# Reordering gathers, combines and row maxima in the opening of a second attention layer

### Which function is being tuned?

```python
x = x + _L0_xcond_ref(_layernorm(x), ctx_1024, ctx_1024, condB_tau[:, None], fside_BxS2_0, ...)
x = x + _L0_ffn_ref(_layernorm(x), ...)   # sum over k of w[t, k] * expert_out[t, k], plus a shared expert
x = x + _L1_xcond_ref(_layernorm(x), ctx_1024, ctx_1024, condB_tau[:, None], fside_BxS2_0, ...)
x = x + _L1_ffn_ref(_layernorm(x), ...)
return x
```

### What does the change do?

VectorE's work lists for item 0 of the second attention spread the combines of items 2 and 3 over all four steps, with MAX ahead in most of them. On GpSimd, the last four gathers of item 3 now stand behind the normalising of item 2, where they stood ahead of it. In item 0's third step the fifth gather of item 4 now stands ahead of the normalising of item 3, as it does for the later items.

```diff
-                OPENING_WORK = ((("MAX", 0), ("C0", 2), ("C1", 2), ("C2", 2)),
-                                (("C3", 2), ("MOM", 2), ("MAX", 0), ("C0", 3), ("C1", 3)),
-                                (("C2", 3), ("MAX", 0), ("C3", 3), ("MOM", 3)),
-                                (("MAX", 0),))
+                OPENING_WORK = ((("MAX", 0), ("C0", 2), ("C1", 2)),
+                                (("C2", 2), ("MAX", 0), ("C3", 2), ("MOM", 2)),
+                                (("MAX", 0), ("C0", 3), ("C1", 3)),
+                                (("MAX", 0), ("C2", 3), ("C3", 3), ("MOM", 3)))
...
                         deviation(0, base + 1)
                         gather(2, 0, 4, 4)
                         output_row_numbers(3, 1)
-                        gather(3, 1)
+                        gather(3, 1, 0, 4)
                         normalise(0, base + 2, 2)
+                        gather(3, 1, 4, 4)
...
                     after_scores(n, 2)
-                    if in_layer(b, 4) and b:
+                    if in_layer(b, 4):
                         gather(b + 4, b % 2, 4, 1)
                     if in_layer(b, 3):
                         normalise(0, n + 3, b + 3)
-                    if in_layer(b, 4) and b == 0:
-                        gather(b + 4, b % 2, 4, 1)
                     if in_layer(b, -1):
                         copy_rows(L, n - 1, b - 1)
```

### Where does the old version spend its time?

The page is one execution under the profiler, slowest core; times in us unless marked ns, Lnnn a source line. Parts: engine busy times, 40 slices in busy tenths (PEclk is TensorE's granted clock), DMA queues, the critical chain, the costliest instruction groups (busy, mean ns, idle before and its releaser), DMA issues. The chain is left out here.

```text
span 1317.0 us, 40274 instructions
## 1 busy us (share of the span) xinstructions
PE 1214.9 (92%) x12798; PEld 941.7 (72%) x12799; DVE 825.5 (63%) x2642; ACT 494.4 (38%) x1255; POOL 556.2 (42%) x706
## 2 busy tenths in 40 slices
PE   3899999999977999999879999999999999999995
PEld 2566666666654888898646666666666889999995
DVE  2357777877776666666566777777765544444442
ACT  1355454545430334443214545444553122121221
POOL 1116566666555001100277677777533213333331
PEclk8899999999989999999979999999997999999998
DMA  5344444446444668875432433333314213354323
GB/s 140 105 122 130 146 124 143 133 134 187 149 126 156 199 186 235 252 226 159 120 96 82 108 95 104 95 105 91 96 40 177 73 37 101 100 151 118 106 33 82
DMA packets 114268, 166.65 MB, mean 127 GB/s; under 512 B 26288, under 2 KB 95120, under 8 KB 113024
## 3 DMA queue, kind: packets, MB, share of 16 engines
q0 software_dynamic: 22672, 58.41, 17.0%
q1 hardware_dynamic: 46496, 54.35, 14.0%
q10 hardware_dynamic: 45024, 52.98, 12.7%
HBM read 87.82 MB, written 63.49 MB: 115 GB/s over the span
## 5 line engine op out<-in xcount | busy, mean ns | idle before, releaser
L1039 DVE TENSOR_REDUCE mx<-banks 112x2 f32<-112x750 f32 x256 | 235.5, 935 | 108.2 <-PE banks L625 95.3
L1882 POOL DMA_INDIRECT xs_d<-xns,idx x160 | 154.5, 966 | 141.8 <-PE banks L647 96.0
L1557 ACT ACTIVATE shared_buf<-banks 125x672 f32<-125x672 f32 x256 | 173.1, 728 | 106.5 <-PE banks L647 105.8
L1896 POOL DMA_INDIRECT kept<-y_d,yidx x128 | 124.6, 973 | 104.0 <-issue 85.7
L911 PEld LDWEIGHTS banks<-xT,attn_buf 128*128 128x128 f32 x1364 | 158.7, 194 | 4.9 <-DVE xT L1423 3.3
L911 PE MATMUL banks<-xT,attn_buf 128*128 128x128 f32 x1364 | 159.0, 277 | 3.1 <-DVE xT L1423 3.1
L856 PE MATMUL banks<-xT,staged 128*128 128x128 f32 x1064 | 142.6, 277 | 6.8 <-DVE staged L1434 6.4
L647 PE MATMUL banks<-attn_buf 18*125 18x112 f32 x3072 | 122.3, 290 | 26.4 <-DVE mx L1039 19.1
L647 PEld LDWEIGHTS banks<-attn_buf 18*125 18x125 f32 x3072 | 99.5, 189 | 54.1 <-DVE mx L1039 28.2
L856 PEld LDWEIGHTS banks<-xT,staged 128*128 128x128 f32 x1064 | 129.1, 192 | 11.4 <-DVE xT L1423 7.6
L625 PE MATMUL banks<-attn_buf 17*112 17x375 f32 x1024 | 118.3, 532 | 12.2 <-DMA attn_buf<-qT 9.1
(11 more groups left out here) (214 smaller groups left out, 1949.5 us busy)
## 6 DMA issues: line engine op xcount, KB each, us to landing
shared_buf<-xs_d SPq DMA_DIRECT2D x136, 128.0 KB, 2.4
y_d<-shared_buf ACTq DMA_DIRECT2D x132, 128.0 KB, 2.6
ringbuf<-in_we SPq DMA_DIRECT2D x6, 2176.0 KB, 8.3
ringbuf<-in_we POOLq DMA_DIRECT2D x32, 384.0 KB, 4.6
attn_buf<-attn_buf SPq DMA_DIRECT2D x128, 93.8 KB
attn_buf<-in_ctxT ACTq DMA_DIRECT2D x29, 375.0 KB
xs_d<-zrow ACTq DMA_DIRECT2D x16, 512.0 KB
y_d<-zrow ACTq DMA_DIRECT2D x16, 512.0 KB
```

Of the source, the lines that this page charges most:

```text
L1039: dve.tensor_reduce(mx[:, i % 2, 2 * p:2 * p + 2], banks[0:Q, 2 * p:2 * p + 2, 0:S], AX.X, ALU.max).then_inc(s_max, 1)
L1557: act.activation(pT[:, slot:slot + 2, :], banks[0:KT, first_bank:first_bank + 2, 0:ST * Q], ACT.Exp, scale=0.25).then_inc(s_exp, 1)
L1882: pool.indirect_dma_start(xs_d[L.number], bass.IndirectOffsetOnAxis(ap=idx[:, b % 2, k:k + 1], axis=0), rows, None).then_inc(s_scat[b % 2] ...
L1896: pool.indirect_dma_start(yg[:, u, k, :], None, y_d, bass.IndirectOffsetOnAxis(ap=yidx[:, u, k:k + 1], axis=0)).then_inc(s_gat[u][k * 4 // ...
```

### How fast was the old version?

| | |
|---|---|
| median of 3 runs | 1317.15 us (1314.86 to 1318.7) |
| the profiled execution | 1318.7 us, span 1317.0 us |
| PE (TensorE) busy | 1214.9 us, 92% |
| DVE (VectorE) busy | 825.5 us, 63% |
| POOL (GpSimd) busy | 556.2 us, 42% |
| ACT (ScalarE) busy | 494.4 us, 38% |
| mean granted TensorE clock | 0.964 |

### What was expected?

The prediction took TensorE to bound the opening of the second attention. A 4.2 us stall on item 3's normalised rows plus 2.5 us for a possible clock fall gave 1323.9 us, range 1317.0 to 1329.5.

### Faster or slower?

Run time went up by 0.7%.

The changed kernel took 1325.15 us (median of 12 runs, 1312.77 to 1330.2) against 1314.97 us for the kernel before, timed beside it (12 runs, 1308.32 to 1321.15): ratio 1.007, 95% interval 1.0049 to 1.0093. It is slower, by about 9 us. Executions more than 1.5% longer than the fastest of the same kernel are left out of all ratios and means of this document, though not of the medians; this touches two of 17 of the kernel before in the last comparison and one of 45 of the changed kernel. Its profiled execution took 1326.04 us, with a span of 1324.4 us and a mean granted clock of 0.960 (before: 0.964).

A forecast was written before the change was run, and what follows sets the result against it.

The forecast's parts named there:

- What bounds the opening: Opening of the second attention: TensorE is nearly always busy, idling in short waits, and the change shortens none of them.
- VectorE's earlier maxima: Opening: VectorE takes score maxima about 1 us sooner, but they are already ready when TensorE asks.
- The delay in GpSimd's queue: Item 3's normalising ends 8.2 us later, at about 712.4; TensorE wants it at 708.12, so idles 4.2 us.
- The moments of item 3: VectorE's moments of item 3, though later, should be ready by about 707 and not end the wait.
- No repetition: Items behind the stall: GpSimd has slack in the next item, so the delay is not repeated.
- The clock: Behind the stall, at 712: idle time may pull the clock down for up to 4 us more; counted as 2.5 us.
- The sum: Whole kernel: 4.2 us of TensorE stall plus 2.5 us for the clock, giving 1323.9 us.

The follow-up runs named there:

- the last comparison: The changed kernel with 12 idle matmuls ahead of item 3's transpose, against the kernel before: 1324.4 us against 1318.51, ratio 1.0055.

### Why was the prediction right?

The main cause of the slowdown is a wait of TensorE. In the opening of the second attention its transpose of item 3 waits about 4 us (4.05 us in the profile of the changed kernel, none before) for rows that GpSimd normalises too late. The clock can fall behind that wait, and did in both profiled executions of this change, where that cost more than the wait itself (5.6 us by the first).

- **What bounds the opening** (the first steps of the second attention, about 680 to 710 us). The prediction held that only what TensorE waits for counts, and that VectorE's earlier maxima shorten no such wait. With VectorE's lists changed and the gathers left alone the kernel measured 0.9983 of the time before (0.9948 to 1.0017): no gain that can be measured, though a small one isn't excluded.
- **The delay in GpSimd's queue.** GpSimd normalises each item from the moments that VectorE takes of it. The delay was summed as 2.0 us (moments of item 2 behind one more pair of products and a maximum), 4.9 us (four gathers) and 1.3 us (one more gather), 8.2 us in all, against 4.0 us of slack between the old end of the normalising and TensorE's need, so 4.2 us of stall. The trace has 4.05 us. Both of its ends lay 2.0 to 2.4 us later than forecast, 714.44 and 710.54 for 712.4 and 708.12, as that execution was 1.1 us late before the opening and the clock then fell 4 us earlier in it. That shift moved both sides nearly alike. The terms fit too: the moments of item 2 came 3.8 us later (695.10 for 691.34), 1.4 us beyond the shift for a forecast of 2.0, and from the end of item 2's normalising to the end of item 3's it took 16.9 us where it had taken 10.4, 6.5 us more for a forecast of 6.2.
- **Which part does it.** It takes both to make the 4 us. With the gathers moved and VectorE's lists as before TensorE waited 1.75 us (ratio 1.0025, 1.0001 to 1.0049), with VectorE's lists changed alone 1.32 us. In the changed kernel the late moments of item 2 also hold back the four gathers: GpSimd stood idle for 8.58 us ahead of the normalising that precedes them. The 1.32 us come by a way that the sum doesn't have: with the gathers left alone it was item 3's own moments, ready at 708.23, that came too late. In the changed kernel that way is hidden behind the longer queue.
- **The moments of item 3** were said to be ready at about 707 and not to end the wait. They came at 709.26, which is 707 plus the 2.3 us of shift, and TensorE waited until 714.59, so they didn't end it.
- **No repetition.** The delay was said not to recur in the next items. Behind the stall, from 716 to 1000 us, TensorE waited for GpSimd's normalised rows once, for 1.1 us, and the kernel before has the same single wait of 1.1 us.
- **The clock.** The prediction counted 2.5 us for a fall of the clock that might follow the stall, "for up to 4 us more". In the profiled execution it did fall, for 13.6 us, and cost 5.6 us (29.4 us for matmuls that took 23.8), more than the bound of 4; in a second profile of the same change the clock was as low for as long, and the matmuls took 29.3 us. The bound was mis-sized: it took 8 us at the lower clock, near what was seen before the change, as the length of such a fall. As a mean the term was near: the changed kernel spent 5.0 us more at the lower clock than the kernel before (98.7 and 93.7 us), which at half speed is 2.5 us. That difference alone is uncertain (± 7.3 us), so that 2.5 us is near the mean is partly luck: it stands for a fall that costs some 5.6 us where it comes.
- **What makes the clock fall.** The two profiled executions with a wait of 4 us had the fall behind it. Two with the wait filled by matmuls whose result nobody reads (22 in the one, 12 in the other) did not: the clock was at 1.00 there, and the same matmuls took 23.4 us where they took 29.4. So in the profiled executions the fall goes with TensorE's idleness and not with work of other engines that was pushed back. Over all runs this is less firm. With 22 the kernel spent 82.4 us instead of 98.7 at the lower clock and took 1320.6 instead of 1324.1 us (means, 3.5 ± 3.8 us less), though the matmuls held the transpose back by 2.1 us; with 12 it took 1323.7 us, with 99.4 us at the lower clock, and nothing was gained. What the profiled executions show agrees with what the Trainium skill says in "TensorE: Matmul & The Clock Gate", section "What's actually happening": the throttled clock is the default, and activity releases it.
- **The sum.** 4.2 + 2.5 = 6.7 us was forecast. The runs give 10.2 us (medians, 1325.15 and 1314.97; the ratio of 1.007 makes it 9.2) and, in a second comparison of the same change, 5.0 us (1323.32 and 1318.29). Both are consistent with the sum. The 44 executions of the changed kernel on record have a mean of 1324.3 us, 6.2 us above the mean of 35 of the kernel before (1318.1 us), taken at other times. The sum doesn't hold for a single execution: in the profiled ones wait and fall together made the opening 9.7 us longer while the whole span grew by 7.4 us, as the kernel before spent longer at the lower clock near the end of the attention (about 24 us for 10 between 970 and 1050 us). Whether that is chance is open.

Left open is how often the clock falls behind the stall. Twelve idle matmuls, 2.94 us, kept it up in the one execution that was profiled, but over 12 runs that kernel was no faster than the changed one (ratio 1.0055), and a wait of 1.3 us was followed by a fall in the profile of the kernel with VectorE's lists alone. No run here shows the clock of single executions other than the profiled ones by place.

### What carries over to other kernels?

An engine that is less than half busy, as GpSimd is here at 42%, can still be the one that stops the bottleneck, where its queue is in order and a needed result stands behind work that nobody wants yet. Before moving work in such a queue, take for each result that the bottleneck needs its slack (when it ends, when it is wanted; here 4.0 us) and compare it with the sum of all that the change puts ahead of it, with the waits for other engines that the moved work now sits behind. An idle time of TensorE of some us should be priced at its own length plus the matmuls behind it at the lower clock, the second as a cost that may or may not come: here 4 us of waiting and 5.6 us behind it in the profile, while the mean of the runs rose by 6 us.

### What did the runs show of the hardware?

- The clock goes with the spread of this kernel: the kernel before, with nothing changed, lay between 1309.54 and 1327.5 us in 35 runs, and a run's time goes with the time that it spent at the lower clock (correlation 0.90).
- The length of one wait alone doesn't tell whether a fall follows: in the profiles a wait of 1.32 us was followed by one, a wait of 1.75 us was not.
- A float matmul of identity on identity of 128 columns shows as two records and takes 0.24 us of TensorE at full clock (22 in 5.18 us, 12 in 2.94 us), near twice what was reckoned (2.9 us for 22).
